# Causal attention in one unrolled pipeline over all batches, with 64-row score products

## The diff under test

The loops over batches become one unrolled sequence of steps over the 64 head pairs of all batches, -17 to 139; in each step an engine does its share of several stages, each at a fixed distance (`AT_...`) behind the scores. The projections, rotations and transposes of later batches and of later quarters of the queries stand between the steps, and each pair's part of the output product is added up in one bank after its values. The heads of a pair are now two that use different key heads (the columns of wq and rows of wo are reordered on the host), so that queries and keys need no zeros: each head is a product of 64 rows in its own half of the array and its own bank. PSUM: three banks for scores, of which a pair takes two, and one each for transposes, values, projections, side transposes and the output. The scores of both query tiles of a pair are made in one step, as are their maxima; the reciprocal is one instruction for a pair. The mask is four products of 128 columns a pair where it was two of 256.

```diff
-SCORE_BANKS = (0, 1, 6, 7)
-
-TURN_LAG = 5
-COPY_LAG = 4
-VALUES_LAG = 6
-SLOTS = 8
-
...
+    PAIRS = BATCH * B_PAIRS
+    UNITS = PAIRS * TPB
     CHUNK = BANK
-    QCHUNKS = B_HEADS * B_HD // CHUNK
-    GROUPS = B_PAIRS // 2
+    CHUNKS = B_HEADS * B_HD // CHUNK
+    QUARTERS = BATCH * CHUNKS
+    PER_QUARTER = UNITS // QUARTERS
+    PER_BATCH = UNITS // BATCH
+    CPAIRS = B_PAIRS // CHUNKS
     SCALE = 1.0 / 8.0
     HEADS_CHUNK = CHUNK // B_HD
-    NORM_STEPS = tuple(UNITS // 2 + 4 * n for n in range(3))
-    PROJ = 4 + TPB * QCHUNKS
+    PSLOTS, OSLOTS = 8, 4
+    AT_TURN, AT_VALUES, AT_O_OUT, AT_PROJECT, AT_ADD = 5, 8, 9, 11, 12
+    AT_NORM = (-28, -25, -22)
+    AT_Q, AT_QT = (-12, -10), (-5, -3)
+    AT_HT, AT_K, AT_KT, AT_V = -17, (-16, -14), (-9, -7), (-8, -6)
+    FIRST, END = AT_HT, UNITS + AT_ADD
+    TRANS, VALS, PROJ, SIDE, Y = 3, 4, 5, 6, 7
...
-        kr = t.sb("b_kr", [P, TPB, B_KV, 2, B_HD])
-        v = t.sb("b_v", [P, TPB, B_KV * B_HD])
-        qr = t.sb("b_qr", [P, QCHUNKS, TPB, CHUNK])
-        kz = t.sb("b_kz", [P, B_KV, 2, SEQ])
-        qT = t.sb("b_qT", [P, B_PAIRS, SEQ])
+        kr = t.sb("b_kr", [P, TPB, CHUNK])
+        v = t.sb("b_v", [P, 2, TPB, CHUNK])
+        qr = t.sb("b_qr", [P, 2, TPB, CHUNK])
+        kT = t.sb("b_kT", [P, 2, CHUNKS, SEQ])
+        qT = t.sb("b_qT", [P, 2, CPAIRS, SEQ])
         nmax, total, inv = (t.sb("b_" + s, [P, UNITS, 2]) for s in ("nmax", "total", "inv"))
-        prob = t.sb("b_prob", [P, SLOTS, 2, SEQ])
+        prob = t.sb("b_prob", [P, PSLOTS, 2, SEQ])
         probT = t.sb("b_probT", [P, 3, 2, TPB, SEQ])
-        oT = qr[:, :, :, :].rearrange("p c t n -> p (c t n)").rearrange("p (j n) -> p j n", n=SEQ)
-        (s_kzero, s_hT_ps, s_hT, s_proj, s_rope_mul, s_v, s_r, s_kT_ps, s_kT, s_qT_ps, s_qT, s_score, s_nmax, s_exp,
-         s_inv, s_prob, s_probT_ps, s_probT, s_pv, s_oT, s_y, s_h0, s_x) = (
+        oT = t.sb("b_oT", [P, OSLOTS, SEQ])
+        zero_bf = t.sb("b_zero_bf", [P, P], BF16)
...
+        def score(j, i):
+
+            lo, step = ((0, 1), (0, 2), (1, 1))[j % 3]
+            return ps[:, lo:lo + step + 1:step, i * P:(2 * i + 1) * P]
+
+        def first_head(j):
+
+            return (0, 1, 0)[j % 3]
...
+                def project(what, n, i):
+
+                    at = projections.index((what, n, i))
+                    b, c = (n, 0) if what != "q" else divmod(n, CHUNKS)
+                    w = {"k": m.wk, "v": m.wv, "q": m.wq}[what]
+                    pe.wait_ge(s_side, side("h", b, 0))
+                    if at:
+                        last = projections[at - 1]
+                        if last[0] == "v":
+                            pe.wait_ge(s_v, last[1] * TPB + last[2] + 1)
+                        else:
+                            pe.wait_ge(s_rope_mul, 3 * roped(*last))
+                    for k in range(KD):
+                        mm = pe.matmul(ps[:, PROJ, :], hT[:, k, i * P:(i + 1) * P], w[:, k, c * CHUNK:(c + 1) * CHUNK],
+                                       start=(k == 0), stop=(k == KD - 1))
+                    mm.then_inc(s_proj, 1)
+
+                def turn_side(what, n, g):
+
+                    at = sides.index((what, n, g))
+                    if at:
+                        pe.wait_ge(s_side, at)
+                    if what == "h":
+                        pe.wait_ge(rms.done, n * TPB + TPB)
+                    else:
+                        pe.wait_ge(s_r, roped(what, n))
+                    for a in range(2):
+                        for i in range(TPB):
+                            at = slice((2 * g + a) * P, (2 * g + a + 1) * P)
+                            src = {"h": hr, "k": kr}[what][:, i, at] if what != "q" else qr[:, n % 2, i, at]
+                            tr = pe.transpose(ps[:, SIDE, (a * TPB + i) * P:(a * TPB + i + 1) * P], src, ident)
+                    tr.then_inc(s_side_ps, 1)
+
+                def scores(j):
+
+                    _, b, c, r, _, _ = place(TPB * j)
+                    n = b * CHUNKS + c
+                    if j:
+                        pe.wait_ge(s_exp, 2 * TPB * j - TPB)
+                    pe.wait_ge(s_side, max(side("k", b), side("q", n)))
+                    for i in range(TPB):
+                        for a in range(2):
+                            lo = a * B_HD
+                            pe.matmul(score(j, i)[:, a, :], qT[lo:lo + B_HD, n % 2, r, i * P:(i + 1) * P],
+                                      kT[lo:lo + B_HD, b % 2, c, 0:(i + 1) * P], start=True, stop=False, tile_position=(lo, 0))
+                        for a in range(2):
+                            mm = pe.matmul(score(j, i)[:, a, i * P:], m.ident_bf[:, :], m.causal_bf[:, :], start=False, stop=True)
+                    mm.then_inc(s_score, 1)
+
+                def turn(u):
+
+                    j, b, c, r, i, keys = place(u)
+                    pe.wait_ge(s_prob, u + 1)
+                    pe.wait_ge(s_probT, u)
+                    for a in range(2):
+                        for k in range(i + 1):
+                            tr = pe.transpose(ps[:, TRANS, (a * (i + 1) + k) * P:(a * (i + 1) + k + 1) * P],
+                                              prob[:, u % PSLOTS, a, k * P:(k + 1) * P], ident)
+                    tr.then_inc(s_probT_ps, 1)
+
+                def values(j):
+
+                    _, b, c, r, _, _ = place(TPB * j)
+                    pe.wait_ge(s_probT, TPB * j + TPB)
+                    pe.wait_ge(s_v, TPB * b + TPB)
+                    if j:
+                        pe.wait_ge(s_oT, j)
+                    for k in range(TPB):
+                        for a in range(2):
+                            lo = a * B_HD
+                            mm = pe.matmul(ps[lo:lo + B_HD, VALS, k * P:SEQ], v[:, b % 2, k, (2 * c + a) * B_HD:(2 * c + a + 1) * B_HD],
+                                           probT[:, j % 3, a, k, k * P:SEQ], start=(k == 0), stop=(k == TPB - 1),
+                                           tile_position=(0, lo))
+                    mm.then_inc(s_pv, 1)
+
+                def project_out(j):
+
+                    b, r = divmod(j, B_PAIRS)
+                    if r == 0:
+                        if b:
+                            pe.wait_ge(s_x, 2 * b - 1)
+                        pe.matmul(ps[:, Y, :].rearrange("p (a n) -> p a n", n=P), zero_bf[:, :],
+                                  m.ident_bf[:, :].unsqueeze(1).to_broadcast([P, BANK // P, P]), start=True, stop=False)
+                    pe.wait_ge(s_oT, j + 1)
+                    for i in range(TPB):
+                        mm = pe.matmul(ps[:, Y, i * DIM:(i + 1) * DIM], oT[:, j % OSLOTS, i * P:(i + 1) * P], m.wo[:, r, :],
+                                       start=False, stop=(r == B_PAIRS - 1 and i == TPB - 1))
+                    mm.then_inc(s_projected, 1)
...
+                for s in range(FIRST, END):
+                    j = pair_at(s, 0)
+                    if j is not None:
+                        scores(j)
+                    if 0 <= s - AT_TURN < UNITS:
+                        turn(s - AT_TURN)
+                    j = pair_at(s, AT_VALUES)
+                    if j is not None:
+                        values(j)
+                    j = pair_at(s, AT_PROJECT)
+                    if j is not None:
+                        project_out(j)
+                    p = projection_at(s)
+                    if p:
+                        project(*p)
+                    p = side_at(s)
+                    if p:
+                        turn_side(*p)
...
+                def rotate(what, n, i):
+
+                    r = roped(what, n, i) - 1
+                    dve.wait_ge(s_proj, projections.index((what, n, i)) + 1)
+                    if r >= 2:
+                        dve.wait_ge(s_r, r - 1)
+                    src = ps[:, PROJ, :].rearrange("p (h d) -> p h d", d=B_HD)
+                    cos, sin = (const(m, s)[:, i * B_HD:(i + 1) * B_HD].unsqueeze(1).to_broadcast([P, HEADS_CHUNK, B_HD])
+                                for s in ("cos", "sin"))
+                    by_cos, by_sin = (mul[:, r % 2, a, :].rearrange("p (h d) -> p h d", d=B_HD) for a in range(2))
+                    dve.tensor_tensor(by_cos, src, cos, ALU.mult).then_inc(s_rope_mul, 1)
+                    half = B_HD // 2
+                    for lo, other in ((0, half), (half, 0)):
+                        dve.tensor_tensor(by_sin[:, :, lo:lo + half], src[:, :, other:other + half], sin[:, :, lo:lo + half],
+                                          ALU.mult).then_inc(s_rope_mul, 1)
...
+                for s in range(FIRST, END + 1):
+                    j = pair_at(s, TPB)
+                    if j is not None:
+                        dve.wait_ge(s_exp, 2 * TPB * (j + 1))
+                        dve.reciprocal(inv[:, TPB * j:TPB * (j + 1), :], total[:, TPB * j:TPB * (j + 1), :]).then_inc(s_inv, 1)
+                    j = pair_at(s, 0)
+                    if j is not None:
```

(153 more changed lines are left out.)

154 lines of the change are left out of this document (14 added, 140 removed).

## What the kernel has to compute

```python
NHEADS, KVHEADS, HEAD_DIM = 32, 8, 64
h = _rms(x, ln_w)                     # x is layer-normalised before
q = (h @ wq).reshape(B, S, NHEADS, HEAD_DIM)
k = (h @ wk).reshape(B, S, KVHEADS, HEAD_DIM)
v = (h @ wv).reshape(B, S, KVHEADS, HEAD_DIM)
q, k = _rope(q, k)
k = jnp.repeat(k, 4, axis=2)
v = jnp.repeat(v, 4, axis=2)
scores = jnp.einsum('bqhd,bkhd->bhqk', q, k) / np.float32(np.sqrt(HEAD_DIM))
scores = jnp.where(causal[None, None], scores, jnp.float32(-1e+30))
attn = jax.nn.softmax(scores, -1)
o = jnp.einsum('bhqk,bkhd->bqhd', attn, v).reshape(B, S, NHEADS * HEAD_DIM)
x = x + o @ wo
```

## Where the time went without the edit

| | before |
|---|---|
| time, median of 3 runs (range) | 1434.83 us (1432.51 to 1437.77) |
| the profiled execution: time, span | 1432.63 us, 1430.7 us |
| TensorE busy (matmul; weight load) | 1293.3 us (90%); 1005.0 us (70%) |
| VectorE, ScalarE, GpSimd busy | 727.7 us, 633.7 us, 528.4 us |
| mean granted TensorE clock | 0.961 |
| first transpose of the stage (L847) to last output product (L905) | 234.0 us to 636.2 us |

### Its profile

How to read it: one execution, slowest core, us unless ns; L and a number is a source line. 1 busy time by engine, 2 the same in 40 slices (tenths; PEclk the granted TensorE clock), 3 DMA queues, 4 the chain that set the end, 5 groups by cost and what they waited for, 6 DMA issues and landing times. The chain is left out here.

```text
span 1430.7 us, 22109 instructions
## 1 busy us (share of the span) xinstructions
PE 1293.3 (90%) x7508; PEld 1005.0 (70%) x7508; DVE 727.7 (51%) x1670; ACT 633.7 (44%) x1615; POOL 528.4 (37%) x498
## 2 busy tenths in 40 slices
PE   4679985999999998977999999988999997999997
PEld 3556663566565564656888888877988986778885
DVE  4366654572564644846333333375555555733335
ACT  2646661552542533623334444345555553343432
POOL 1320003542443434523544555403222231355544
PEclk8979997999999999996999999999999998999999
DMA  6011101000000000015111111000000001243432
GB/s 224 1 39 33 32 18 45 1 2 0 0 0 0 0 0 0 0 32 160 44 45 44 44 44 44 1 20 1 1 2 1 1 1 49 84 125 104 119 83 89
DMA packets 43299, 54.85 MB, mean 38 GB/s; under 512 B 6592, under 2 KB 36032, under 8 KB 42976
## 3 DMA queue, kind: packets, MB, share of 16 engines
q1 hardware_dynamic: 43232, 53.97, 12.5%
HBM read 48.58 MB, written 1.18 MB: 35 GB/s over the span
## 5 line engine op out<-in xcount | busy, mean ns | idle before, releaser
L115 PE MATMUL ps<-c_hT,c_w_parts 128*128 128x512 f32 x768 | 181.4, 392 | 0.6 <-DVEq L1234 0.6
L115 PEld LDWEIGHTS ps<-c_hT,c_w_parts 128*128 128x128 f32 x768 | 143.3, 189 | 29.1 <-issue 0.7
L1035 POOL TENSOR_TENSOR b_prob<-b_prob,b_inv 128x256 f32<-128x256 f32 (+1 forms) x128 | 104.6, 826 | 100.5 <-DVE b_inv L956 100.5
L115 PE MATMUL ps<-e_hT,e_up 128*128 128x512 f32 x576 | 139.9, 396 | 0.1
L1006 ACT ACTIVATE b_prob<-ps,b_nmax 128x128 f32<-128x128 f32 (+1 forms) x256 | 105.4, 420 | 72.5 <-DVE b_nmax L951 72.5
L1642 POOL TENSOR_TENSOR d_prob<-d_prob,d_inv 128x512 f32<-128x512 f32 x64 | 66.6, 1040 | 175.5 <-DVE d_inv L1604 175.3
L1290 POOL TENSOR_TENSOR c_act<-c_hidden,c_act 128x512 fp32r<-128x512 f32 x64 | 81.6, 1296 | 133.6 <-ACT c_act L1191 133.6
L115 PEld LDWEIGHTS ps<-e_hT,e_up 128*128 128x128 f32 x576 | 108.9, 190 | 25.0 <-DVE e_hidden L1881 0.7
L882 PE MATMUL ps<-b_kz,b_qT 128*128 128x256 f32 (+1 forms) x256 | 115.1, 535 | 2.9 <-ACT b_qT L996 2.9
L684 DVE TENSOR_REDUCE a_nmax<-ps 128x2 fp32r<-128x512 f32 x128 | 81.6, 686 | 58.1 <-PE ps L570 57.8
L115 PE MATMUL ps<-c_w_parts,c_act 128*128 128x256 f32 x768 | 97.3, 282 | 5.6 <-DVE c_gate L1058 4.6
(11 more groups left out here) (313 smaller groups left out, 2792.4 us busy)
## 6 DMA issues: line engine op xcount, KB each, us to landing
c_w<-in_L_ffn_w SPq DMA_DIRECT2D x48, 256.0 KB, 3.1
e_raw<-in_e_blocks SPq DMA_DIRECT2D x24, 384.0 KB, 3.2
e_spread<-e_weights SPq DMA_DIRECT2D x16, 384.0 KB, 4.3
a_kz<-a_kT SPq DMA_DIRECT2D x128, 32.0 KB, 1.8
e_spread<-e_weights SPq DMA_DIRECT2D x16, 256.0 KB, 4.4
wq<-in_L_ffn_wq SPq DMA_DIRECT2D x1, 2048.0 KB, 11.6
wo<-in_L_ffn_wo SPq DMA_DIRECT2D x1, 2048.0 KB, 17.0
wq<-in_L_xattn_Wq SPq DMA_DIRECT2D x1, 2048.0 KB, 11.4
```

The source lines that it names most:

```text
L115: mm = pe.matmul(out, lhsT[a], rhs[b], start=start and n == 0, stop=stop and n == len(terms) - 1)
L1035: pool.tensor_tensor(p, p, inv[:, u, :].unsqueeze(2).to_broadcast([P, 2, keys]), ALU.mult).then_inc(s_prob, 1)
```

## Timing with the edit

Slower: a run takes 0.78% more time than it did.

| | before | after |
|---|---|---|
| time, median of 5 runs | 1432.78 us | 1446.67 us |
| ratio, 95% interval | | 1.0078 (1.0056 to 1.0100) |
| span of the profiled execution | 1430.7 us | 1439.4 us |

The account below looks back on a forecast made before the run. TensorE was taken to bound the stage: sixteen quarters 308 us, keys and values 15, normalisations 10, prologue 12, drain 8, giving 353 against 404, 51 less, so about 1385 us, between 1362 and 1412.

Parts of the forecast that it names:

- That two 64-row products overlap like the value products: Score products of a pair: two 64-row halves overlap as value products do, saving 0.5 us a pair, 30 us over 64 pairs.
- That the gaps go: TensorE's gaps in projection phases, pair-loop fill and drain, and low-duty batch starts vanish, saving 25 to 35 us in all.
- 10 us for normalisations: Addition to the stage's time for normalisations on VectorE: 10 us.
- 12 for the prologue: Addition to the stage's time for the prologue: 12 us.
- 8 for the drain: Addition to the stage's time for the drain: 8 us.
- One transpose bank: A pair's second transpose waits for VectorE, about 1.9 us behind the scores; a pair without a projection takes about 4.2 us.
- A pair with a projection: Time of a pair in whose step a projection lies: about 5.1 us, side turns apart.
- side turns: The turns on the side (side transposes) beside the pairs: 0.2 us.
- four quarters of 19.3: A quarter of a batch, four pairs with two projections, takes 19.3 us; sixteen of them 308 us.
- a third of 15 for keys and values: Keys and values of three batches add 15 us to the stage.
- The slower side: Slower only if 64-row products do not overlap and coupled waits bring pairs over 6 us: about 1445 us, chance 0.04.

## Afterwards

### Why the prediction was wrong

The forecast was 1385 us, 51 less than before: 30 us won by score products side by side and 25 to 35 by gaps that one long pipeline closes, less some new waits. The kernel took 1446.67 us, ratio 1.0078 (1.0056 to 1.0100).

**The main cause.** TensorE sets the time of this stage, and the change took only 6.9 us of work from it (busy 378.27 us before, 371.38 after) while its idle time grew from 26.0 to 42.1 us. Neither of the two gains arrived. The overlap was lost at the full-row products between the score products, and the old gaps were replaced by new waits, 24.0 us of them on the one transpose bank, 11.1 of that in three waits behind normalisations. With the normalisation's later parts moved by four steps, and nothing else, the kernel took 1432.43 us (ratio to before 0.9985, interval 0.9962 to 1.0007), so this one placement cost as much as the whole slowdown; so did the place of the masks (1431.10 us with the masks put first).

**That two 64-row products overlap like the value products: right in itself, wrong in this kernel.** This is the step that failed on the work. The forecast took 0.5 us a pair from the value products (0.80 us for eight in a row) and left out what stands between the score products: full-row mask products, and full-row transposes in front. With full-row scores put back alone a packed pair took 6.27 us against 6.17, so the halves gave 0.10 us a pair, about 6.4 us and not 30. With the masks put first, so that the four products stand in a row, they took 0.86 us where full-row ones take 1.37, which is the forecast's 0.5; the masks then had more columns, so the pair fell only to 6.01 us, and the kernel to 1431.10 us (ratio 0.9962). The first break costs about 0.1 us of waiting, and short products behind a break do not gain (0.42 us against 0.45). That a change of tiling drains the array is also stated in the Trainium skill, TensorEngine Tiling (Array Packing), Key Properties.

**That the gaps go: wrong.** TensorE's idle time in the stage was 26.0 us before and 42.1 after, so that even closing every gap could not have given the upper part of the 25 to 35 us, unless the clock rose too, and it stayed at 0.97. The forecast counted the gaps of the old phases as closed and had 10 us for normalisations, 12 for the prologue (the work ahead of the first scores) and 8 for the drain behind the last. The prologue took 27.3 us: TensorE was busy for 19.1 of them, more than the 12 by itself, and with a single projection bank it waited five times for VectorE's rotation, up to 1.54 us, 6.8 in all. The drain took 12.4 us, 10.9 of them busy. Three times in the stage TensorE waited over 3 us behind a normalisation, and about then its clock was at 1.2 GHz for 3.4, 6.8 and 3.4 us; moving these parts to pairs in which TensorE has projections gave 13 us by the ratios.

**One transpose bank: seen, at a fair size.** The forecast let TensorE wait for a copy some 1.9 us behind the scores in pairs without a projection, 4.2 us a pair. They take 4.57, with 0.56 us of waiting. Moving the transposes behind the other work of a step made them 4.16 us, and gave 6 us by the ratios (1441.56 us, ratio 1.0034, interval 1.0013 to 1.0055); the profiled executions, with 10 us more at the lower clock in the moved one, show none of it.

**A pair with a projection, forecast at 5.1 us and 0.2 for side turns: mis-sized.** It takes 6.17 us, all of it TensorE's work, and it is the commonest pair. Its scores and masks take 1.39 us, a projection 1.82, the long transposes 0.54 and the side transposes 0.54. The forecast gives no working for the 5.1, and the sizes of before already give more. A pair of the old loop held TensorE for 3.16 us, from the start of its value products at 378.15 to that of the next pair's at 381.31; its scores (L882) and masks (L884) took 1.61 us of that. TensorE's timeline of before:

```profile
378.95 1.12 PE L882 MATMUL ps<-b_kz,b_qT 128*128 128x512 f32 x2
379.91 0.27 PE L884 MATMUL ps<-causal_bf,ident_bf 128*128 128x256 bf16 x1
380.02 0.38 PE L895 MATMUL ps<-consts,b_prob 128*128 128x128 f32 x2
380.24 0.60 PE L882 MATMUL ps<-b_kz,b_qT 128*128 128x256 f32 x2
380.67 0.27 PE L884 MATMUL ps<-causal_bf,ident_bf 128*128 128x256 bf16 x1
380.78 0.60 PE L895 MATMUL ps<-consts,b_prob 128*128 128x128 f32 x4
381.31 0.87 PE L833 MATMUL ps<-b_probT,b_v 128*64 128x256 f32 x8
```

With a sixteenth of a batch's output product (14 us, so 0.88), a projection (1.82) and side transposes (0.44 in front of full-row products) that is 6.30 us, and 5.8 less the 0.5 hoped for, not 5.3. Of the 0.5, scores and masks gave 0.22 (1.61 us before, 1.39 after), and the side transposes took 0.10 back. Over a whole batch it is the same: from the start of a score product at 404.92 us to the same place of the next batch, 503.77, takes 98.85 us, where the forecast's terms gave 85.5 (four quarters of 19.3, a third of 15 for keys and values, a third of 10 for normalisations). By its own terms, with 0.2 us for every pair's side turns, a quarter is 19.4 and sixteen are 310, not 308, a small slip. Before, a batch took about 101 us (35 + 52 + 14), of which TensorE was busy for 95.0 (29.87 + 51.59 + 13.52). That work less 8 us of overlap is 87.0 us, above the 85.5; part of it ran at the lower clock, but there was next to no room for new waits. This is why the kernel with the normalisation moved and the transposes last stays at 1430.99 us.

**The slower side.** The forecast said that it ends slower only if the 64-row products do not overlap and coupled waits bring a pair to over 6 us, 1445 us. The time came out at 1446.67 and pairs at over 6 us, but only half of it for that reason: the overlap was lost to breaks, and the 6.17 us are TensorE's own work without a wait. The waits lay at the normalisations, in the prologue and in the short pairs; for the score banks TensorE waited only 3.3 us, twice. That the two times nearly agree is in part luck. A chance of 0.04 for slower was far too small for a change that leaves the bounding engine nearly the same work.

**Left open.** Why short 64-row products behind a break gain nothing was not taken apart: their weight loads (one per product) or the refill after the break are both possible. The prologue was not tried with more projection banks. The clock's lower stretches differ from one execution to the next (in the profiled ones of the changed kernel and its variants 13.7 to 30.7 us of the stage, from the first scores on) and only one execution of each kernel was profiled, so a gain of a few us is not separated from them.

### What to carry to other kernels

Before pricing a pipeline that fills an engine's gaps, add up that engine's work alone, by distances between starts: here it was 378 us of 404, so gaps could give 26 us at most, and every new shared bank or in-order neighbour had to be paid from that. Products on parts of the array paid here when they stood in an unbroken row; with full-array products between them most of the gain was gone. In an engine's program order, put a lump of side work (here 3.7 us of normalisation) where the engine that sets the time has its own long work to do.

### What the runs showed of the hardware

- Changing between full-row and 64-row products cost about 0.1 us each time it showed: masks 0.22 us behind short 64-row products and 0.11 behind full-row ones, side transposes 0.54 us in front of 64-row products and 0.44 in front of full-row ones. Behind the long 64-row products it did not show (masks 0.12 us).
- Four float32 products of two heads (twice 128, twice 256 columns) took 1.37 us on full rows, 1.05 us on halves with masks between, 0.86 us on halves in a row.
- TensorE's granted clock fell to 0.50 (1.2 GHz) during a wait of 3.52 us and stayed there for 6.8 us, until about 388.7: scores and masks took 2.40 us (384.99 to 387.39) and not 1.39. Behind the other waits of over 3 us it was low for 3.4 us each. Shorter waits differ: with the normalisation later, three pairs waited 1.89 us at the ends of batches, and the clock fell behind one of them, for 3.4 us.
- One of VectorE's two scalings in the normalisation was three times as long each of the three times that GpSimd added at that moment (the two together 1.68 us in place of 0.73). The instructions of that tile in after (duration in ns, least, median and most), then in the kernel with the later normalisation:

```profile
L254 DVE TENSOR_SCALAR b_hn<-x,b_ln_mean,b_ln_r x8: 404/408/1362, 228.3 to 477.7; 128x256 f32<-128x256 f32 x8
```

```profile
L254 DVE TENSOR_SCALAR b_hn<-x,b_ln_mean,b_ln_r x8: 403/407/414, 228.2 to 478.4; 128x256 f32<-128x256 f32 x8
```

GpSimd's addition ran from 377.37 to 378.74 us, and VectorE's two scalings from 377.21 to 378.89. The Trainium skill, SBUF — State Buffer, SBUF: two separate sides, says that VectorE in its two-port modes and GpSimd hold a shared pair of ports exclusively, for a whole instruction. The trace agrees: the long scaling took 1362 ns in place of 404, and ended 0.15 us after GpSimd's addition of 1.37 us.
